# Rebuilding the start and the end of a gated cross-attention and feed-forward block: order of the first products, weight preparation, and feed-forward steps

### What does this kernel compute?

```python
def fake_quant(w):                      # 127 = 2**7 - 1
    scale = max(abs(w)) / 127
    return clip(round(w / scale), -128, 127) * scale

def attention(q, k, v):                 # all 128 wide, 16 heads of 64
    dots = heads(q @ Wq) @ heads(k @ Wk).T * 64 ** -0.5
    dots = where(mask | causal, -fmax, dots)
    return merge(softmax(dots) @ heads(v @ Wv)) @ Wo + bo

def linear(x, W, b, A, B):
    return x @ fake_quant(W).T + b + 2.0 * (x @ A.T) @ B.T

x = x + tanh(g_xattn) * attention(layernorm(x), ctx, ctx)
h = gelu(linear(layernorm(x), W_fc, b_fc, A_fc, B_fc))
x = x + tanh(g_ffn) * linear(h, W_proj, b_proj, A_proj, B_proj)
```

### What does the change do?

Context is turned before the layernorm is done, and all key products precede the query products; the first copies are shared by ScalarE and VectorE, and the loads are reordered (Wq, Wk, Wv in halves, the mask of four batches first). The additive mask moves from GpSimd (two operations) to VectorE (one operation on the raw bytes). The weight maximum is found by two TensorE transposes through bank O1 in place of `partition_all_reduce`; the whole weight preparation goes through O1, one step in each of slots 18 to 26, with LOOPS 4 in place of 6. In the feed-forward, all four up products of a group run into the four A banks, followed by all down products of the group before. The last group's output and store are cut in two.

```diff
-LOOPS = 6
+LOOPS = 4
 # sync
-            sp.dma_start(Wk_raw[:, HALF:], Wk[:, HALF:]).then_inc(ld_wk1, 16)
-            sp.dma_start(X_b[:, 2:6], x_v[:, 2:6]).then_inc(ld_x1, 16)
+            sp.dma_start(Wq_raw[:, HALF:], Wq[:, HALF:]).then_inc(ld_wq1, 16)
+            sp.dma_start(Wv_raw[:, 0:HALF], Wv[:, 0:HALF]).then_inc(ld_wv0, 16)
...
+            for n in range(2):
+                b = BATCHES - 4 + 2 * n
+                sp.wait_ge(f_out, GROUPS + n)
+                sp.dma_start(out_v[:, b:b + 2, :], X_b[:, b:b + 2, :]).then_inc(stored, 16)
 # gpsimd
-            def batch_bias(i, c):
-                pool.tensor_tensor(bias[:, c % 2, :], maskf[:, bass.ds(b * P, P)], past[:, :],
-                                   ALU.mult).then_inc(bias_half, 1)
-                pool.tensor_tensor(bias[:, c % 2, :], bias[:, c % 2, :], causal[:, :], ALU.add)\
...
-                    pool.wait_ge(wprep, 2)
-                    pool.partition_all_reduce(wall[:, :], wabs[:, :], P, RMAX)\
-                        .then_inc(wmax_ready, 1)
 # scalar
+            def first_v_copy(w):
+                act.wait_ge(v_done, w + 1)
+                act.activation(v[:, 0, w // 2, 512 * (w % 2):512 * (w % 2) + 512],
+                               FIRST_V_BANKS[w][:, :], ACT.Copy).then_inc(v0_act, 1)
 # vector
+            def batch_bias(i, c):
+                dve.scalar_tensor_tensor(out=bias[:, c % 2, :],
+                                         in0=maskb[:, bass.ds((4 * i + c) * P, P)], scalar=BIG,
+                                         in1=causal[:, :], op0=ALU.mult, op1=ALU.max)\
+                    .then_inc(bias_done, 1)
 # slot(i, c), in place of the bias on GpSimd
                     mask_max(i, c, 3)
+                if there(i, c + 1):
+                    batch_bias(i, c + 1)
...
                     inverse(i, c, 0)
...
+            def weight_max():
+                dve.wait_ge(wmax_turned, 1)
+                dve.tensor_reduce(wmax[:, :], O1[0:2, 0:P], AX.X, ALU.max).then_inc(wprep, 1)
+                dve.wait_ge(wprep, 3)
+                dve.tensor_copy(wrow[:, :], wmax[:, 0:1].to_broadcast([2, P])).then_inc(wprep, 1)
...
-            slot(0, 0, first_filler)
-            weight_range()
+            slot(0, 0)
+            slot(0, 1, gate_wo)
             dve.wait_ge(ld_x2, 16)
-            slot(0, 1)
+            dve.wait_ge(ld_mask, 16)
...
+            def filler(b):
+                if b == 18:
+                    weight_range()
+                if b in (18, 19):
+                    lora_b(b - 18)
+                if b == 20:
+                    weight_max()
+                if b == 21:
+                    weight_scale()
+                if b in (21, 22):
+                    quantise(b - 21)
+                if b in (23, 24):
+                    add_lora(b - 23)
...
 # tensor
-            turn(0, 0, TURN_0)
+            first_turn(C, T0, 2 * P).then_inc(c0_turned, 1)
+            pe.wait_ge(ln_done, 1)
+            first_turn(xn, T1, 0).then_inc(turn_done, 1)
+            pe.wait_ge(c0_lo, 1)
             for j in range(FEATS):
...
+                first_project(Wk_hi, Wk_lo, j, 2 * P)
+            for j in range(FEATS):
                 if j % 4 == 0:
                     pe.wait_ge(wq_lo, j // 4 + 1)
-                    pe.wait_ge(wk_lo, j // 4 + 1)
-                project_qk(0, 0, j, FIRST_BANKS[j])
+                first_project(Wq_hi, Wq_lo, j, 0).then_inc(qk_done, 1)
...
+                if filler:
+                    filler()
                 if there(i, c - 1):
                     turn_probs(i, c - 1, 2)
                     turn_probs(i, c - 1, 3)
...
                 if filler:
-                    filler()
+                    pe.wait_ge(*filler_read[4 * i + c])
                 if there(i, c - 1):
                     attend(i, c - 1)
...
+            def turn_range():
+                pe.wait_ge(wprep, 2)
+                pe.transpose(O1[0:2, 0:P], wabs[:, :], ident[:, :]).then_inc(wmax_turned, 1)
+            def turn_max():
+                pe.wait_ge(wprep, 4)
+                pe.transpose(O1[:, 0:2], wrow[:, :], ident[0:2, 0:2]).then_inc(wmax_turned, 1)
...
+            fillers = {18: lambda: lora_b(0), 19: lambda: lora_b(1), 20: turn_range, 21: turn_max,
+                       23: lambda: lora_ba(0), 24: lambda: lora_ba(1), 25: lambda: turn_weights(0),
+                       26: lambda: turn_weights(1), 31: lambda: turn_x(0), 32: lambda: turn_x(1)}
...
+            for b in range(LAST + LEAD, BATCHES + 1):
                 if b == 32:
-                    first_ups()
+                    ups(0)
                 slot(LOOPS, b - LAST, fillers.get(b))
...
+            ups(1)
+            slot(LOOPS, BATCHES + 1 - LAST)
+            turn_x(2)
+            downs(0)
+            for c in range(2, GROUPS):
+                ups(c)
+                if c + 1 < GROUPS:
+                    turn_x(c + 1)
+                downs(c - 1)
+            downs(GROUPS - 1)
```

More of the change, by code:

```diff
@@ L117, in build @@
         FIRST_BANKS = (A0, A1, A2, A3, O0, O1, T1, T0)
[L118 to L122, removed]
+        FIRST_V_BANKS = (T0, T1, O1, O0)
+        TURN_1 = O0
+        TURN_X = (O1, O1, O1, O0, O1, O0, O1, O0)
+        (ld_wq0, ld_wq1, ld_wk0, ld_wk1, ld_x0, ld_x1, ld_x2, ld_c0, ld_c1, ld_mask0, ld_mask, ld_wv0,
+         ld_wv1, ld_wo, ld_bias, ld_gate, ld_ffn, ld_lora) = (sem(n) for n in (
@@ L198, in _ @@
                 load_ctx(i, 3)
[L200 to L205, removed]
+            for c in range(GROUPS - 1):
+                sp.wait_ge(f_out, c + 1)
+                sp.dma_start(out_v[:, 4 * c:4 * c + 4, :], X_b[:, 4 * c:4 * c + 4, :])\
+                    .then_inc(stored, 16)
+            for n in range(2):
+                b = BATCHES - 4 + 2 * n
+                sp.wait_ge(f_out, GROUPS + n)
+                sp.dma_start(out_v[:, b:b + 2, :], X_b[:, b:b + 2, :]).then_inc(stored, 16)
+            sp.wait_ge(stored, 16 * (GROUPS + 1))
         @block.gpsimd
@@ L264, in slot, with wk_split, wv_split, gate_biases @@
                     pair_resid(i, c // 2 + 2)
-            pair_rstd(0, 0)
[L267 to L271, removed]
-            pair_rstd(0, 1)
[L273 to L279, removed]
+            def wk_split():
+                pool.wait_ge(w_hi, 2)
+                pool.tensor_tensor(Wk_lo[:, HALF:], Wk_raw[:, HALF:], Wk_hi[:, HALF:].bitcast(F32),
+                                   ALU.subtract).then_inc(wk_lo1, 1)
+            def wv_split(n):
+                pool.wait_ge(wv_hi, n + 1)
+                cut = slice(HALF * n, HALF * n + HALF)
+                pool.tensor_tensor(Wv_lo[:, cut], Wv_raw[:, cut], Wv_hi[:, cut].bitcast(F32),
+                                   ALU.subtract).then_inc(wv_lo, 1)
+            def gate_biases():
+                pool.wait_ge(gates_ready, 1)
+                pool.wait_ge(ld_bias, 32)
+                pool.tensor_tensor(gbias[:, :, :], gbias[:, :, :],
+                                   gates[:, :].unsqueeze(2).to_broadcast([P, 2, P]), ALU.mult)\
+                    .then_inc(gbias_ready, 1)
+                pool.wait_ge(gbias_ready, 1)
+            pair_rstd(0, 0)
+            wk_split()
+            pair_rstd(0, 1)
+            wv_split(0)
+            wv_split(1)
+            slot(0, 0)
+            gate_biases()
             pair_resid(0, 0)
             pair_resid(0, 1)
-            for c in range(LEAD):
-                slot(0, c)
-                if c == 0:
-                    pool.wait_ge(wprep, 2)
-                    pool.partition_all_reduce(wall[:, :], wabs[:, :], P, RMAX)\
-                        .then_inc(wmax_ready, 1)
+            slot(0, 1)
             with pool.Fori(0, LOOPS) as i:
@@ L304, in _ @@
                 slot(LOOPS, b - LAST)
-                if b == 30:
-                    group_rstd(0, 0)
-                if b == 31:
[L308 to L314, removed]
+                if b == 28:
+                    group_rstd(0)
+                if b in (29, 30):
+                    group_resid(b - 29)
+                if b == 29:
+                    group_rstd(1)
+                if b == 31:
+                    group_rstd(2)
+                if b == 32:
+                    group_resid(2)
+            for c in range(3, GROUPS):
+                group_rstd(c)
+                group_resid(c)
         @block.scalar
@@ L356, in job, with slot @@
                     qk_copy(i, c // 2 + 1, 4 * (c % 2) + which, A[n % 4])
-            def slot(i, c):
+            def first_v_copy(w):
+                act.wait_ge(v_done, w + 1)
+                act.activation(v[:, 0, w // 2, 512 * (w % 2):512 * (w % 2) + 512],
+                               FIRST_V_BANKS[w][:, :], ACT.Copy).then_inc(v0_act, 1)
+            def slot(i, c, filler=None):
                 jobs = pair_there(i, c, 1)
@@ L362, in slot @@
                     probT_copy(i, c - 1, 0)
+                first = isinstance(i, int) and 4 * i + c == 0
                 if there(i, c):
```

(237 more changed lines are left out.)

268 lines of the change are left out of this document (107 added, 161 removed).

### What did one profiled run look like?

How to read it: one execution, slowest core, us unless ns; L and a number is a source line. 1 busy time by engine, 2 the same in 40 slices (tenths; PEclk the granted TensorE clock), 3 DMA queues, 4 the chain that set the end, 5 groups by cost and what they waited for, 6 DMA issues and landing times. The chain is left out here.

```text
span 496.6 us, 14254 instructions
## 1 busy us (share of the span) xinstructions
PE 455.5 (92%) x4503; PEld 416.8 (84%) x4503; DVE 339.1 (68%) x1647; ACT 336.5 (68%) x1281; POOL 206.9 (42%) x255
## 2 busy tenths in 40 slices
PE   0963899999999999999999999999999988689997
PEld 0962799999999999999999999999989977579996
DVE  3483477777777777777777777777789678645541
ACT  2555277777777777777777777777767767454451
POOL 2440545454545454544444444444444334523320
PEclk9987799999999999999999999999999999999999
DMA  7800000000000000000000000000000000000112
GB/s 231 234 19 0 12 2 13 2 12 0 11 0 11 0 11 0 11 0 11 0 11 0 11 0 11 0 11 0 3 1 2 2 1 1 1 1 23 43 42 65
DMA packets 14668, 10.01 MB, mean 20 GB/s; under 512 B 2128, under 2 KB 12896, under 8 KB 14640
## 3 DMA queue, kind: packets, MB, share of 16 engines
q1 hardware_dynamic: 14080, 9.00, 6.1%
q10 hardware_dynamic: 560, 0.66, 0.4%
HBM read 7.56 MB, written 2.10 MB: 19 GB/s over the span
## 5 line engine op out<-in xcount | busy, mean ns | idle before, releaser
L249 POOL TENSOR_TENSOR prob<-prob,invsum 128x512 f32<-128x512 f32 x128 | 132.7, 1042 | 206.3 <-DVE invsum L494 198.9
L341 ACT ACTIVATE prob<-prob,rowmin 128x128 f32<-128x128 f32 x512 | 198.4, 395 | 2.0 <-DVE rowmin L486 2.0
L486 DVE CUSTOM_DVE_ANT_0 prob<-A,bias 128x128 f32<-128x128 f32 x512 | 112.9, 286 | 61.1 <-PE A L790 56.1
L350 ACT ACTIVATE probT<-T 128x512 f32<-128x512 f32 x64 | 37.9, 592 | 94.2 <-PE T L804 94.2
L341 ACT ACTIVATION_READ_ACCUMULATOR prob<-prob,rowmin 128x1 f32 x512 | 100.0, 195 | 0.0
L335 ACT ACTIVATE qk<-A 128x512 f32<-128x512 f32 x124 | 69.4, 585 | 14.8 <-PE A L734 14.6
L804 PE MATMUL T<-ident,prob 128*128 128x128 f32 x512 | 68.8, 277 | 10.8 <-POOL prob L249 10.8
L790 PE MATMUL A<-qk 64*128 64x128 f32 x1024 | 67.3, 282 | 5.3 <-DVE v L469 4.9
L790 PEld LDWEIGHTS A<-qk 64*128 64x128 f32 x1024 | 61.2, 192 | 11.1 <-issue 10.4
L832 PE MATMUL O<-Wo_sb,headT 128*128 128x128 f32 x512 | 65.6, 281 | 4.4 <-DVE headT L507 3.5
L804 PEld LDWEIGHTS T<-ident,prob 128*128 128x128 f32 x512 | 56.8, 141 | 15.0 <-POOL prob L249 11.1
(11 more groups left out here) (152 smaller groups left out, 764.3 us busy)
## 6 DMA issues: line engine op xcount, KB each, us to landing
C<-in_ctx SPq DMA_DIRECT2D x16, 128.0 KB, 2.1
out<-X SPq DMA_DIRECT2D x8, 256.0 KB, 2.3
prob<-in_L_xattn_Wk SPq DMA_DIRECT2D x2, 256.0 KB, 5.6
prob<-in_L_xattn_Wq ACTq DMA_DIRECT2D x2, 256.0 KB, 6.0
probT<-in_L_xattn_Wv SPq DMA_DIRECT2D x1, 512.0 KB, 7.4
maskb<-in_mask_BxS_bf SPq DMA_DIRECT2D x1, 512.0 KB, 7.2
Wo_sb<-in_L_xattn_Wo SPq DMA_DIRECT2D x1, 512.0 KB, 10.5
X<-in_x SPq DMA_DIRECT2D x1, 256.0 KB, 6.8
```

The source lines that it names most:

```text
L249: pool.tensor_tensor(pr, pr, invsum[:, c % 2, 4 * g:4 * g + 4].unsqueeze(2) .to_broadcast([P, 4, P]), ALU.mult).then_inc(prob_done, 1)
L341: e = act.activation(prob[:, c % 2, h, :], prob[:, c % 2, h, :], ACT.Exp, bias=rowmin[:, c % 2, h:h + 1], scale=-1.0, accum_out=rowsum[:, ...
L350: act.activation(probT[:, 4 * g:4 * g + 4, :], T0[:, :].rearrange("p (h j) -> p h j", h=4), ACT.Copy).then_inc(probT_act, 1)
L486: m = dve.tensor_tensor_reduce(prob[:, c % 2, h, :], A[g][:, n * P:n * P + P], bias[:, c % 2, :], 1.0, FMAX, ALU.add, ALU.min, rowmin[:, c ...
```

### How long did it take before?

| | before |
|---|---|
| time, median of 3 | 500.02 us (496.76 to 500.58) |
| profiled execution: time, span | 498.3 us, 496.6 us |
| TensorE busy | 455.5 us (92%) |
| VectorE busy | 339.1 us (68%) |
| ScalarE busy | 336.5 us (68%) |
| GpSimd busy | 206.9 us (42%) |
| granted TensorE clock, mean | 0.985 |

### What was expected?

TensorE bounds the middle (busy 338.12 of 340 us), so gains come only at the two ends: 10.8 + 1.2 + 4 + 4 + 0.8 - 1.8 = 19 us, giving 481 us, between 474 and 488.

### What happened to the run time?

New time over old: 0.9533, so faster.

| | before | after |
|---|---|---|
| time, median | 499.9 us (496.76 to 500.58, 4 runs) | 476.04 us (475.3 to 476.5, 4 runs) |
| profiled execution: time, span | 498.3 us, 496.6 us | 475.3 us, 473.5 us |
| TensorE busy | 455.5 us (92%) | 453.1 us (96%) |
| VectorE busy | 339.1 us | 342.5 us |
| GpSimd busy | 206.9 us | 179.2 us |

The kernel became faster: the ratio of the times is 0.9533, with a 95% interval of 0.9491 to 0.9575. TensorE does almost the same work in 23 us less.

The account below looks back on a forecast made before the run.

Parts of the forecast that it names:

- The largest term: At the start, TensorE's 10.83 us wait for GpSimd's probability tile goes: 10.8 us, plus 1.2 us for no low clock afterwards.
- the early start: First two score blocks: key products not waiting for the layernorm and a lighter slot 0 bring them forward about 4 us.
- the end: Last slots, TensorE idle 7.5 us: weight preparation moved to slots 18 to 26 and runs of four products win some 4 us.
- the divided store: Feed-forward at the end: its matmuls stay, and a store cut in two gives about 0.8 us.
- The feared way to the other side: Bias on VectorE delays inverses, value copies and next scores 0.7 us in each of 32 slots: costs 22 us, ending at 503.
- the charge of 1.8 us: Loss for VectorE taking over every batch's bias and for TensorE waiting on a read of bank O1 in nine filler slots.

### Why was the prediction right, and which terms were mis-sized?

The prediction was 481 us, between 474 and 488; measured were 476.04. Its sum for the gain was 19 us; the two profiled spans differ by 23.07. "Slot 1" below is the stretch of the kernel from the scores (queries by keys) of batch 1 to those of batch 2, and so on for the others.

Main cause, shown: the kernel is 23.9 us faster (499.9 to 476.04), and about half of that is one `partition_all_reduce` on GpSimd that is gone from slot 1. Leaving it out of the kernel before took slot 1 from 24.37 to 12.06 us and the time from 498.67 to 487.38. Putting it back alone, with a result that nobody reads, took the kernel after from 476.04 to 489.07 us.

1. The largest term was right. The prediction took the 10.83 us for which TensorE waited on GpSimd, plus 1.2 us for the low clock behind it, as 12.0 us. Removing the operation alone shortened slot 1 by 12.31 us; the time fell by 11.3 us, because in that run's last slots the clock fell once more. The row of the operation itself is 0.37 us long: the cost stands in 5.5 us of idle GpSimd ahead of it and 7.2 us behind it, which the prediction took whole from TensorE's wait without saying what they are. All of slot 1 shortened by 13.64 us: the other 1.33 us is in the main a block of scores that took 3.56 us at a clock near one half after an idle stretch of 3.87 us, and now takes 2.06 us. That last part is in part luck: with the preparation moved four slots later, and with the first up products moved, the same block of unchanged code took 3.58 and 3.39 us in the profiled execution.

2. The term that was too small is the early start. The prediction counted "about 4 us" for first products that don't wait for the layernorm and for a lighter slot 0. Measured were 5.55 us until the first scores and 1.83 us in slot 0, 7.38 us. The prediction ascribed the first part to the order of the key products. But moving one line of the kernel before, so that VectorE normalises before it stands at the load of Wq, gave 3.07 of the 5.55 us (and 2.7 us of time, 498.67 to 495.95). Key products first, and the other changes to the loads and copies, are left with 2.5 us at most; they were not taken apart, and neither was slot 0. What was overlooked was a stall in program order: VectorE's wait for a weight in front of work that had its input.

3. The term that was too large is the end. The prediction took about half of TensorE's 7.5 us of idle time in the last slots as won, plus 0.8 us for the divided store, less 1.8 us for VectorE and the waits on bank O1: 3.0 us. Measured were 2.06 us, made up otherwise than forecast. The weight preparation moved into slots 18 to 25, where TensorE had been busy for 97.62 of 97.92 us, and lengthened them by 4.86 us: 3.82 us of it TensorE's own work, 1.04 us new idle time. That the work costs its full length in a full stage had not been counted; only the wait had. Slots 26 to 30, and all from slot 31 to the end with the feed-forward, gave back 3.09 and 3.83 us. TensorE's idle time in the last slots hardly fell, from 8.8 to 7.4 us.

4. The idle time of the last slots is not free room. With the preparation four slots later, so that its last steps fell there, the kernel was 0.9 us longer from the scores of batch 2 to the end (436.5 us, after 435.6). With the first two runs of four up products (5.6 us of TensorE work) put behind the last slot, it was only 2.15 us longer from the scores of batch 31 to the end. The two blocks of heads around the first run then followed each other in 8.56 us in place of 10.40 us. So the runs hold up the last batches' work where they stand, and hide only some 2 us of their 5.6.

5. The feared way to the other side did not occur: VectorE making every batch's bias was to delay each slot by 0.7 us. Slots 2 to 17 took 195.87 us before and 195.88 us after, so this part of the charge of 1.8 us was nothing. Of the other part, the waits on bank O1, the 1.04 us of new idle time in slots 18 to 25 is the most that can be theirs. VectorE has slack while TensorE sets the slot: it is busy for 249.29 of 320 us in the middle, TensorE for 318.05.

6. The parts of the last 3.83 us are only partly shown. At most 2.15 us is the place of the first up products: that is what eight of them between the last slots give over none, and the kernel before already had two there. From the end of the last addition to the end of the span it is 2.3 us in place of 2.9 us with half the store, 0.6 us where the prediction had 0.8. The rest was not isolated.

The Trainium skill, page "GPSIMD Engine Reference", section "2.1 Instruction dispatch", says that the first call into a freshly loaded kernel of this engine pays a load of about 6 us that no instruction of the profile shows. The gap ahead of the operation has about that size: 5.5 us in the kernel before, 5.5 and 5.8 us in the two runs that put it back. That it is this load no run here shows. The traces also show a gap behind the operation, 7.0 to 7.4 us, of which that section says nothing and which is the larger part of the cost.

### What carries over to other kernels?

Look for "issue" idle time on GpSimd around a short row of a different kind of operation. In this case a 0.37 us `partition_all_reduce` took 11.3 us of the kernel before's time and 13.0 us of the kernel after's, because plain GpSimd work on the critical path stood behind it; two in a row cost no more than one. A maximum over partitions by two TensorE transposes and a VectorE reduce avoids it: the two slots that took it in here, 20 and 21, became 0.12 and 0.43 us longer, other steps of the preparation included.

Before moving work out of a stage with gaps, read the busy time of the stage it goes to: into one at 99.7% it cost its full length here. And walk each engine's first instructions in program order, asking what stands behind a wait for a load that does not need it.

### What did the runs show of the hardware that was not expected?

The passage between plain GpSimd operations and the program's first `partition_all_reduce` took 5.5 to 5.8 us on the way in and 7.0 to 7.4 us on the way out, with a constant as with the weights' maxima for input, and none of it is a row of the trace. Whether a later one pays again was not run.

TensorE's granted clock can fall from 2.4 to 1.2 GHz (1.00 to 0.50) after an idle stretch of only 1.53 us, with shorter gaps in the two us ahead of it, and need not: after that same gap in the same slot it fell in the kernel with the later preparation (scores of 3.58 us) and stayed in the kernel after (2.06 us). One such fall moves the end by over 1 us, as much as the smaller effects of this study, so times of kernels that differ by 1 us do not rank them.
